# Graph layer with its first weight product put last in TensorE's step, and everything behind SiLU one step later

## Chip, cores and metric

The kernel runs on one core of one Trainium2 chip. The metric is the device time of one execution in microseconds; the kernel before was timed three times. One further execution was recorded by the hardware profiler, and all rows below come from it.

## What is computed

The input is x (8 graphs of 1024 nodes with 128 features) and a dense adjacency matrix per graph. Four blocks follow one another, each added to x: a graph layer, a mixture of 8 experts with two chosen for each node, a second graph layer, and a second expert network. The change touches only the first block and the routing behind it. Cut to that:

```python
x = x + gnn0(layernorm(x), adj)          # the block that is changed
x = x + moe(layernorm(x))                # its routing (top 2 of 8) is made in the same loop
...
def gnn0(x, adj):
    agg = epsilon * x + einsum('bnm,bmd->bnd', adj, x)
    h = einsum('bnd,dh->bnh', agg, W1) + b1            # 128 -> 512, "first product"
    h = silu(h * rsqrt(mean(h * h) + 1e-6) * rms_weight)
    return einsum('bnh,hd->bnd', h, W2) + b2           # 512 -> 128, "second product"
```

## The kernel before

The 8192 nodes are 64 tiles of 128 nodes. The first block ("stage A") is one loop over steps, written out for each engine; in step k each engine runs a list of short stages, and `tile(L)` in that list means "do this for tile k - L, if there is one". So the numbers in `tile(...)` are lags in steps, and the order of the `if` blocks is the order of the instructions in that engine's queue. Engines run ahead of each other only as far as semaphores let them. Tile n takes this way:

- TensorE aggregates it in step n+9 (L1593, 8 products with float32 adjacency). VectorE splits the sum into two float16 halves (L1465 to L1468).
- TensorE transposes them in step n+10 (L1579), ScalarE copies the transposes (L1531), and TensorE makes the first product, 512 wide, later in the same step (L1603, L1604). ScalarE squares and sums it (L1548, `s_sq`).
- GpSimd makes the RMS factor in step n+11 (L1502, L1504, `s_rms`); it waits for `s_sq`.
- VectorE scales by it in step n+12 (L1451, `s_u`), ScalarE applies SiLU (L1535, `s_silu`), TensorE transposes (L1609, `s_st`), ScalarE copies that out (L1552, `s_stc`), all in step n+12.
- TensorE makes the second product in step n+13 (L1615, L1617, `s_y`) and VectorE adds it to x in step n+14 (L1460, `s_x`). There is one PSUM bank for it, so the product of a tile waits until the tile before has been added to x.

Beside this, ScalarE sums a column block of the adjacency for another tile in every step (L1543). VectorE and GpSimd make the layer norm of coming tiles (L1444, L1447, L1509, L1511, L1456) up to step 63.

The routing works on groups of four tiles. Its stages have lags `R_*` and come once in four steps. For a group they are: statistics of the new x on VectorE (`R_STATS`, L457); "Z", GpSimd's power (L526, L528, 4 columns) and then VectorE's normalisation (L471), both in one step (`R_Z`); the transposes of Z in two halves on TensorE (`R_LO`, L477, L559) and ScalarE's copy of them one step later (L549); the logits and the choice of two experts (`R_LG`, `R_PICK`, L567, L480 to L501); the ranks (`R_POS`, L575 to L579, L505 to L519), in the same step as the Z of the next group; and then, for four steps, two scatters in each step by GpSimd (`R_SCAT`, L537).

Three blocks of VectorE work come once: at step T // 2 = 32 the split of the experts' second weights (L641 to L643), and one, two and three steps after the last ranks of a half of the tiles the counts, tables and places (L594 to L635, `route_end_dve`). The counts set `r_pad`, which SyncE waits for before it writes padding rows.

Stage B, the experts, begins at step `B_START` = T + 11 = 75 and is run by the same loop behind what is left of stage A. Its tile j is transposed in step 75 + j (L783), multiplied one step later (L795) and finished in the third (L811, VectorE's L848). SyncE loads and stores for it; between tiles 13 and 20 it also writes the padding of the second half (`pad_expert`, L677, L678). Stages C and D follow.

Of the kernel before, what the change touches and what calls it, by code (L numbers as in the profile page):

```python
# [32 lines left out]
P = 128  # L33
B, N, D = 8, 1024, 128
T = B * N // P
TB = N // P
H0 = 512
HC = H0 // P
# [26 lines left out]
BIAS_ROWS = 96  # L65
# [30 lines left out]
def at_least(eng, sem, n):  # L96

    if n > 0:
        eng.wait_ge(sem, n)
# [13 lines left out]
def build(nc, inp, out):  # L113
    with ExitStack() as ctx:
# [119 lines left out]
        s_y = sem("s_y")  # L234
# [181 lines left out]


        SCATTERS = 2
        R_STATS, R_Z, R_LO, R_LG, R_PICK, R_POS, R_SCAT = 17, 19, 20, 22, 22, 23, 24
        LAG_A = R_SCAT + 2 * RT // SCATTERS - 1  # L420

        def graph_loads(t):
# [933 lines left out]
        def _(dve):  # L1356
# [84 lines left out]
            def emit(tile):  # L1441
                if (t := tile(0)) and t.n >= TB:
                    dve.wait_ge(s_x1 if t.n < 2 * TB else s_x2, 16)
                    V.bn_stats(bnA[:, t.s % 2], row(x, t.n)).then_inc(s_vc, 1)  # L1444
                    dve.wait_ge(s_vc, t.n + 1)
                    settled(dve, s_passed_v)
                    V.bn_aggr(mvA[:, t.s % 4, :], bnA[:, t.s % 2]).then_inc(s_stats, 1)  # L1447
                if t := tile(12):
                    dve.wait_ge(s_rms, t.n + 1)
                    at_least(dve, s_silu, t.n - 1)  # L1450
                    V.scalar_tensor_tensor(u[:, t.s % 2], ps[:, 3 + t.s % 2], rsA[:, t.s % 4, 1:2], rmsw[:],  # L1451
                                           ALU.mult, ALU.mult).then_inc(s_u, 1)
                if (t := tile(1)) and t.n >= TB:
                    dve.wait_ge(s_rstd, t.n + 1)
                    at_least(dve, s_agg, (t.g - 1) * TB)
                    V.tensor_scalar(xn[:, t.s, 0:D], row(x, t.n), mvA[:, t.s % 4, 0:1], rsA[:, t.s % 4, 0:1],  # L1456
                                    ALU.subtract, ALU.mult).then_inc(s_norm, 1)
                if t := tile(14):
                    dve.wait_ge(s_y, t.n + 1)
                    V.tensor_tensor(row(x, t.n), row(x, t.n), ps[:, 6, 0:D], ALU.add).then_inc(s_x, 1)  # L1460
                if t := tile(9):
                    dve.wait_ge(s_agg, t.n + 1)
                    at_least(dve, s_aggt, t.n - 1)
                    for dst in (agg_f, agg_hl[:, t.s % 2, 0]):
                        ins = V.scalar_tensor_tensor(dst, xn[:, t.s, 0:D], epsx[:, 0:1], ps[:, t.s % 2, 0:D], ALU.mult, ALU.add)  # L1465
                    V.tensor_copy(din[:, t.n:t.n + 1], ps[:, t.s % 2, D:D + 1]).then_inc(s_aggv, 1)
                    dve.wait_ge(s_aggv, t.n + 1)
                    V.tensor_tensor(agg_hl[:, t.s % 2, 1], agg_f, agg_hl[:, t.s % 2, 0], ALU.subtract).then_inc(s_agglo, 1)  # L1468

                if is_tile(tile(16), 0):  # L1470
                    prepare_first()
                if is_tile(tile(17), 0):
                    prepare_second()
                if is_tile(tile(18), 0):
                    prepare_third()
                route_dve_stats(dve, tile)
                route_dve(dve, tile)
# [45 lines left out]
        @block.scalar  # L1523
        def _(act):
            S = nc.scalar

            def emit(tile):
                if t := tile(10):
                    act.wait_ge(s_aggt, t.n + 1)
                    at_least(act, s_h, t.n - 1)  # L1530
                    S.copy(aggT[:, t.s % 2], aggT_ps).then_inc(s_aggc, 1)  # L1531
                if t := tile(12):
                    act.wait_ge(s_u, t.n + 1)
                    at_least(act, s_st, t.n - 1)
                    S.activation(su[:, t.s % 2], u[:, t.s % 2], ACT.Silu).then_inc(s_silu, 1)  # L1535
                if t := tile(LAG_DOUT):
                    p, i = t.s // TB, t.s % TB
                    if t.n == 0:
                        for first in s_adj_first:
                            act.wait_ge(first, 16)  # L1540
                    act.wait_ge(s_adj[p], t.g * 8 + 16 - 8 * p)
                    at_least(act, s_dout, t.n)
                    S.activation(junk_n.rearrange("p (a b) -> p a b", b=P), adjT[:, p, :, i * P:(i + 1) * P], ACT.Identity, accum_out=dout[:, t.n:t.n + 1]).then_inc(s_dout, 1)  # L1543
                route_act(act, tile)
                if t := tile(10):
                    act.wait_ge(s_h, t.n + 1)
                    at_least(act, s_rms, t.n - 3)
                    S.activation(junk, ps[:, 3 + t.s % 2], ACT.Square, accum_out=ssA[:, t.s % 4, 0:1]).then_inc(s_sq, 1)  # L1548
                if t := tile(12):
                    act.wait_ge(s_st, t.n + 1)  # L1550
                    at_least(act, s_y, t.n - 1)
                    S.copy(sT[:, t.s % 2], ps[:, 5]).then_inc(s_stc, 1)  # L1552
                route_act_hi(act, tile)
            lagged(emit, T, LAG_A, following=begin_b(emit_b_act))
            lagged(emit_b_act, NT, LAG_B, begun=B_BEGUN, following=begin_c(emit_c_act, prepare_c_act, 2))
            merged(emit_cd_act)

        @block.tensor
        def _(pe):
# [10 lines left out]
            def emit(tile):  # L1570
                if t := tile(10):
                    if is_tile(t, 0):
                        pe.wait_ge(s_const, 16 * len(CONST))
                        pe.wait_ge(s_bias, 5)
                        pe.wait_ge(s_w1, 3)
                    pe.wait_ge(s_agglo, t.n + 1)
                    at_least(pe, s_aggc, t.n)
                    for h in range(2):
                        mm = M.transpose(aggT_ps[:, h], agg_hl[:, t.s % 2, h], ident16[:])  # L1579
                    mm.then_inc(s_aggt, 1)  # L1580
                if t := tile(9):
                    p, i = t.s // TB, t.s % TB
                    if t.n < 4:
                        pe.wait_ge(s_adj_first[min(t.n, 1)], 16)
                    else:
                        pe.wait_ge(s_adj[p], t.g * 8 + 16 - 8 * p)
                    if t.n:
                        pe.wait_ge(s_norm, (t.g + 1) * TB)
                    at_least(pe, s_aggv, t.n - 1)
                    for m in range(TB):  # L1590
                        if t.n == 0:
                            pe.wait_ge(s_norm, m + 1)
                        mm = M.matmul(ps[:, t.s % 2, 0:D + 1], adjT[:, p, i, m * P:(m + 1) * P],  # L1593
                                      xn[:, p * TB + m, :], start=(m == 0), stop=(m == TB - 1))
                    mm.then_inc(s_agg, 1)
                route_logits(pe, tile)
                route_ranks(pe, tile)
                if t := tile(10):
                    pe.wait_ge(s_aggc, t.n + 1)
                    at_least(pe, s_u, t.n - 1)  # L1600
                    bank = ps[:, 3 + t.s % 2]
                    for n, (a, w) in enumerate(((0, 0), (0, 1), (1, 0))):
                        M.matmul(bank, aggT[:, t.s % 2, a], w1[:, w], start=(n == 0), stop=False)  # L1603
                    M.matmul(bank, ones[0:BIAS_ROWS, :], rows[:, 0:H0], start=False, stop=True).then_inc(s_h, 1)  # L1604
                if t := tile(12):
                    pe.wait_ge(s_silu, t.n + 1)
                    at_least(pe, s_stc, t.n)
                    for c in range(HC):
                        mm = M.transpose(ps[:, 5, c * P:(c + 1) * P], su[:, t.s % 2, c * P:(c + 1) * P], ident[:])  # L1609
                    mm.then_inc(s_st, 1)  # L1610
                if t := tile(13):
                    pe.wait_ge(s_stc, t.n + 1)
                    at_least(pe, s_x, t.n)
                    for c in range(HC):
                        M.matmul(ps[:, 6, 0:D], sT[:, t.s % 2, c * P:(c + 1) * P], w2[:, c, :],  # L1615
                                 start=(c == 0), stop=False)
                    M.matmul(ps[:, 6, 0:D], ones[0:BIAS_ROWS, :], rows[:, H0:H0 + D], start=False, stop=True).then_inc(s_y, 1)  # L1617
                if is_tile(tile(17), 0):
                    prepare()
                route_end_pe(pe, tile)  # L1620
                route_transpose(pe, tile)
# [61 lines left out]
```

## Time and profile before

| | |
|---|---|
| median of 3 runs | 891.52 us (891.36 to 892.09) |
| profiled execution, its own time | 890.67 us |
| its span | 888.8 us (1.87 us less than its time) |
| TensorE, matmuls busy | 798.5 us, 90% of the span |
| VectorE busy | 637.7 us, 72% |
| ScalarE busy | 558.7 us, 63% |
| GpSimd busy | 499.4 us, 56% |
| mean granted clock of TensorE | 0.978 of full speed |

Stage A runs from the start to about 331 us for its aggregations, with a tail behind them. In the profile PE is TensorE's matmul queue, PEld its weight loads, DVE VectorE, ACT ScalarE, POOL GpSimd and SP SyncE; L and a number is a line of the kernel. A busy share over the whole span mixes stages with different limits, so the stretches of stage A have to be read by themselves. Step 25 of TensorE begins at 93.62 us in this trace; the aggregation of the last tile, in step 72, begins at 326.96 us.

### The profile page before, as it was taken

The page shows a single profiled execution, that of the slowest core. Times are in us where ns is not written, and L with a number is a line of the kernel's source. Part 1 is how long each engine was busy: PE and PEld are TensorE (multiplying, and loading weights), DVE is VectorE, ACT ScalarE, POOL GpSimd, SP SyncE. Part 2 cuts the span into 40 slices and gives each one's busy share as a digit, 9 for nine tenths or more (in the row PEclk, how much of TensorE's full clock was granted, in tenths as well). Part 3 has the DMA queues.
Part 4 walks back from the last instruction along what each step waited for, and adds up shares of the span by engine and source line. Part 5 has one row for each costly group of instructions (what it writes and reads, how often), then busy time and mean ns, then how long its engine had stood idle before and what let it go on. Part 6 is the DMA issues. An engine that isn't in the chain of part 4 may idle for free.

```text
span 888.8 us, 22506 instructions
## 1 busy us (share of the span) xinstructions
PE 798.5 (90%) x6665; PEld 654.2 (74%) x6665; DVE 637.7 (72%) x2253; ACT 558.7 (63%) x1232; POOL 499.4 (56%) x697
## 2 busy tenths in 40 slices
PE   2999998999789996887999888699999999999997
PEld 2888886888678884655767654378887888788986
DVE  5658888788888776786778992677776777744663
ACT  0747766777566775655676642356667676766674
POOL 2324787888778777386036657776666663211220
PEclk9979999999999999999999999899999999999999
DMA  9713435051409204687888849866787777534454
GB/s 373 300 46 146 184 129 211 32 220 47 194 25 327 78 31 152 188 254 232 243 241 240 243 115 381 300 196 222 245 282 247 260 253 244 169 109 127 124 186 119
DMA packets 107322, 171.40 MB, mean 193 GB/s; under 512 B 10788, under 2 KB 73828, under 8 KB 105668
## 3 DMA queue, kind: packets, MB, share of 16 engines
q1 hardware_dynamic: 99012, 153.18, 51.2%
q0 software_dynamic: 8192, 16.79, 5.9%
q8 instruction: 56, 0.92, 0.4%
q14 instruction: 62, 0.51, 0.2%
HBM read 134.51 MB, written 29.39 MB: 184 GB/s over the span
## 4 chain that ended last, share of the span: by engine, by line
PE 57%; DVE 15%; POOL 12%; issue 8%; DMA 3%; ACT 2%; SPq 1%; DVEq 1%; ACTq 1%; POOLq 0%
PE ps L1298 12%; PE ps L1196 9%; PE ps L1593 6%; PE ps L795 5%; PE ps L811 4%; POOL expert_rows L537 4%; PE ps L1615 3%; PE ps L1288 3%; PE ps L1311 3%; POOL work L1022 3%; PE ps L1603 3%; PE ps L783 2%; PE ps L1609 2%; POOL work L1511 1%; PE ps L1212 1%
## 5 line engine op out<-in xcount | busy, mean ns | idle before, releaser
L1022 POOL DMA_INDIRECT work<-expert_out,work x128 | 143.3, 1120 | 40.8 <-issue 33.7
L537 POOL DMA_INDIRECT expert_rows<-work x128 | 135.9, 1062 | 44.6 <-issue 28.9
L1593 PE MATMUL ps<-work,adjT 128*128 128x129 f32 x1024 | 133.5, 285 | 9.1 <-DVE work L1396 9.1
L1196 PE MATMUL ps<-adjT,work 128*128 128x512 f32 x256 | 126.2, 618 | 11.6 <-DVE work L1063 11.6
L1298 PE MATMUL ps<-tables,espace 128*128 128x128 f32 x1024 | 133.2, 276 | 2.8 <-DVE espace L1244 1.6
L1593 PEld LDWEIGHTS ps<-work,adjT 128*128 128x128 f32 x1024 | 124.3, 197 | 9.1 <-issue 9.1
L1298 PEld LDWEIGHTS ps<-tables,espace 128*128 128x128 f32 x1024 | 124.3, 192 | 3.9 <-issue 1.9
L823 ACT ACTIVATE adjT<-ps,eb 128x512 f32<-128x512 f32 x92 | 58.2, 684 | 56.0 <-PE ps L795 54.2
L1279 ACT ACTIVATE tables<-ps,btab 128x128 f32<-128x128 f32 x256 | 79.7, 366 | 20.5 <-issue 11.6
L1261 POOL TENSOR_SCALAR work<-work 128x1 f32<-128x1 f32 x64 | 17.1, 268 | 129.5 <-DVE work L1248 97.0
L1244 DVE TENSOR_TENSOR espace<-espace,ws 128x512 f32<-128x512 f32 x128 | 82.0, 681 | 10.3 <-DMA espace<-in_wr 10.2
L1196 PEld LDWEIGHTS ps<-adjT,work 128*128 128x128 f32 x256 | 45.0, 195 | 46.7 <-issue 46.1
L795 PE MATMUL ps<-adjT,espace 128*128 128x512 f16 x276 | 70.2, 392 | 8.3 <-issue 8.1
L1535 ACT ACTIVATE work<-work 128x512 f32<-128x512 f32 x64 | 40.4, 632 | 57.6 <-DVE work L1451 57.4
L811 PEld LDWEIGHTS ps<-work,adjT 128*128 128x128 f16 x1104 | 65.4, 98 | 12.5 <-issue 2.0
L1603 PE MATMUL ps<-w,work 128*128 128x512 f16 x192 | 54.2, 392 | 21.1 <-DVE work L1451 20.6
L1615 PE MATMUL ps<-w,work 128*128 128x128 f32 x512 | 68.9, 278 | 2.1 <-DVE x L1460 2.1
L811 PE MATMUL ps<-work,adjT 128*128 128x128 f16 x1104 | 69.3, 219 | 1.2 <-issue 1.1
L1543 ACT ACTIVATE work<-adjT 128x1024 bf16<-128x1024 f32 x64 | 66.8, 1044 | 0.0
L1270 ACT COPY espace<-ps 128x128 f32<-128x128 f32 x64 | 16.8, 263 | 79.3 <-PE ps L1305 79.0
L1615 PEld LDWEIGHTS ps<-w,work 128*128 128x128 f32 x512 | 63.7, 196 | 2.3 <-issue 2.3
L1465 DVE SCALAR_TENSOR_TENSOR work<-work,epsx,ps 128x128 f32<-128x128 f32 (+1 forms) x128 | 38.6, 343 | 36.8 <-PE ps L1593 36.8
(192 smaller groups left out, 1758.4 us busy)
## 6 DMA issues: line engine op xcount, KB each, us to landing
adjT<-in_adjT SPq DMA_DIRECT2D x65, 512.0 KB, 5.1
espace<-in_wr SPq DMA_DIRECT2D x64, 512.0 KB, 4.3
adjT<-in_adjT SPq DMA_DIRECT2D x7, 4096.0 KB, 14.3
adjT<-expert_rows SPq DMA_DIRECT2D x46, 256.0 KB, 2.9
expert_out<-work SPq DMA_DIRECT2D x46, 256.0 KB, 3.6
work<-espace SPq DMA_DIRECT2D x46, 128.0 KB, 3.0
expert_rows<-work SPq DMA_DIRECT2D x18, 256.0 KB, 2.9
espace<-s_out_rows SPq DMA_DIRECT2D x8, 512.0 KB, 5.7
```

The lines of the kernel that those rows point to most:

```text
L537: G.indirect_dma_start(xs_rows, bass.IndirectOffsetOnAxis(slot[:, ring, k, i:i + 1], 0), zhl[:, ring, i, :], None).then_inc(r_scat[phase(t ...
L795: mm = M.matmul(ps[:, 1 + 2 * (t.n % 2) + c, 0:TS], ew1[:, bass.ds(e * 2 + w, 1), c * P:(c + 1) * P].rearrange("p a b -> p (a b)"), zTb[:, ...
L811: mm = M.matmul(ps[:, 5 + t.n % 2, s * D:(s + 1) * D], hhl[:, t.n % 3, a, c * TS + s * P:c * TS + (s + 1) * P], w2t[:, t.n % W2R, k * D:(k ...
L1022: G.indirect_dma_start(yg[:, par, i, k, :], None, y_rows[q], bass.IndirectOffsetOnAxis(places[:, par, i, k:k + 1], 0)).then_inc(c_gath[par ...
L1196: mm = M.matmul(agg, xsC[:, par, m], adjT[:, slot_of(t.g), h * HALF:(h + 1) * HALF, m * P:(m + 1) * P], start=(m == 0), stop=(m == TB - 1))
L1244: V.tensor_tensor(w, w, ws[:, l * HB:(l + 1) * HB], ALU.add).then_inc(d_weff[l], 1)
L1279: ins = S.activation(hD[l][:, t.s % 2, c * P:(c + 1) * P], ps[:, D_H[l], c * P:(c + 1) * P], ACT.Relu, bias=bias)
L1298: mm = M.matmul(ps[:, D_H[l + 1], c * P:(c + 1) * P], wr[:, t.n % WRR, l, k * HE + c * P:k * HE + (c + 1) * P], hD[l][:, t.s % 2, k * P:(k ...
L1543: S.activation(junk_n.rearrange("p (a b) -> p a b", b=P), adjT[:, p, :, i * P:(i + 1) * P], ACT.Identity, accum_out=dout[:, t.n:t.n + 1]). ...
L1593: mm = M.matmul(ps[:, t.s % 2, 0:D + 1], adjT[:, p, i, m * P:(m + 1) * P], xn[:, p * TB + m, :], start=(m == 0), stop=(m == TB - 1))
L1603: M.matmul(bank, aggT[:, t.s % 2, a], w1[:, w], start=(n == 0), stop=False)
L1615: M.matmul(ps[:, 6, 0:D], sT[:, t.s % 2, c * P:(c + 1) * P], w2[:, c, :], start=(c == 0), stop=False)
```

## The change

In TensorE's list the transposes behind SiLU and the second product are moved ahead of the first product, and both get a lag one larger (12 to 13, 13 to 14). In ScalarE's list the copy of those transposes is moved from near the end of the step to the place right behind the copy L1531, ahead of SiLU, and its lag grows from 12 to 13. The addition to x goes from lag 14 to 15, and all seven lags of the routing grow by one, so that `LAG_A` is 28 instead of 27. SiLU, the RMS factor, the square and the first product keep their lags. `B_START` and the step of the experts' weights don't move.

```diff
-        R_STATS, R_Z, R_LO, R_LG, R_PICK, R_POS, R_SCAT = 17, 19, 20, 22, 22, 23, 24
+        R_STATS, R_Z, R_LO, R_LG, R_PICK, R_POS, R_SCAT = 18, 20, 21, 23, 23, 24, 25
@@ VectorE, emit
-                if t := tile(14):
+                if t := tile(15):
                     dve.wait_ge(s_y, t.n + 1)
                     V.tensor_tensor(row(x, t.n), row(x, t.n), ps[:, 6, 0:D], ALU.add).then_inc(s_x, 1)
@@ ScalarE, emit
                     S.copy(aggT[:, t.s % 2], aggT_ps).then_inc(s_aggc, 1)
+                if t := tile(13):
+                    act.wait_ge(s_st, t.n + 1)
+                    at_least(act, s_y, t.n - 1)
+                    S.copy(sT[:, t.s % 2], ps[:, 5]).then_inc(s_stc, 1)
                 if t := tile(12):
                     act.wait_ge(s_u, t.n + 1)
                     at_least(act, s_st, t.n - 1)
...
                     S.activation(junk, ps[:, 3 + t.s % 2], ACT.Square, accum_out=ssA[:, t.s % 4, 0:1]).then_inc(s_sq, 1)
-                if t := tile(12):
-                    act.wait_ge(s_st, t.n + 1)
-                    at_least(act, s_y, t.n - 1)
-                    S.copy(sT[:, t.s % 2], ps[:, 5]).then_inc(s_stc, 1)
                 route_act_hi(act, tile)
@@ TensorE, emit
                 route_logits(pe, tile)
                 route_ranks(pe, tile)
+                if t := tile(13):
+                    pe.wait_ge(s_silu, t.n + 1)
+                    at_least(pe, s_stc, t.n)
+                    for c in range(HC):
+                        mm = M.transpose(ps[:, 5, c * P:(c + 1) * P], su[:, t.s % 2, c * P:(c + 1) * P], ident[:])
+                    mm.then_inc(s_st, 1)
+                if t := tile(14):
+                    pe.wait_ge(s_stc, t.n + 1)
+                    at_least(pe, s_x, t.n)
+                    for c in range(HC):
+                        M.matmul(ps[:, 6, 0:D], sT[:, t.s % 2, c * P:(c + 1) * P], w2[:, c, :],
+                                 start=(c == 0), stop=False)
+                    M.matmul(ps[:, 6, 0:D], ones[0:BIAS_ROWS, :], rows[:, H0:H0 + D], start=False, stop=True).then_inc(s_y, 1)
                 if t := tile(10):
                     pe.wait_ge(s_aggc, t.n + 1)
                     at_least(pe, s_u, t.n - 1)
...
-                if t := tile(12):
...
-                if t := tile(13):
...
                 if is_tile(tile(17), 0):
                     prepare()
```

The two blocks of TensorE that are taken out at the end are those that are put in above, with the lags 12 and 13.

## Rows read from the trace of the kernel before

**Rows 1.** Stretches: length; PE, PEld, DVE, ACT, POOL busy; PEclk, DMA share, GB/s
```profile
174.98:194.23 19.25, 17.92 (x168) 15.93 (x166) 15.49 (x76) 13.82 (x30) 15.88 (x27) 1.00 0.61 242
296.19:313.90 17.71, 17.71 (x168) 15.88 (x166) 12.94 (x63) 13.84 (x30) 13.11 (x21) 1.00 0.31 94
```

**Rows 2.** Waits in 73 to 331 us: engine, line waited for, total, times, longest
```profile
PE ps L1603 <- DVE work L1451: 19.4, 14, 3.3
```

**Rows 3.** Timeline of TensorE: step 25, and step 32's wait; start, us
```profile
93.73 2.00 PE L1593 MATMUL ps<-work,adjT 128*128 128x129 f32 x16
95.57 0.81 PE L1603 MATMUL ps<-w,work 128*128 128x512 f16 x3
96.44 0.60 PE L1609 MATMUL ps<-ident,work 128*128 128x128 f32 x4
96.87 1.06 PE L1615 MATMUL ps<-w,work 128*128 128x128 f32 x8
97.83 0.28 PE L1579 MATMUL ps<-ident,work 128*128 128x128 f16 x2
...
129.03 0.81 PE L1603 MATMUL ps<-w,work 128*128 128x512 f16 x3 [1.34 <-DVE work L1451]
```

**Rows 4.** Timeline of ScalarE in step 25
```profile
94.20 0.63 ACT L1535 ACTIVATE work<-work 128x512 f32<-128x512 f32 x1
94.73 1.05 ACT L1543 ACTIVATE work<-adjT 128x1024 bf16<-128x1024 f32 x1
...
95.77 1.00 ACT L549 COPY work<-ps 128x1024 f16<-128x1024 f16 x1
96.66 0.61 ACT L1548 ACTIVATE work<-ps 128x512 f32<-128x512 f32 x1
97.15 0.21 ACT L1548 ACTIVATION_READ_ACCUMULATOR work<-ps 128x1 f32 x1
97.24 0.59 ACT L1552 COPY work<-ps 128x512 f32<-128x512 f32 x1
```

**Rows 5.** Timeline of GpSimd, steps 30 and 31: RMS factor, then Z
```profile
117.72 0.19 POOL L1502 TENSOR_SCALAR work<-work 128x1 f32<-128x1 f32 x1
...
122.14 0.19 POOL L1502 TENSOR_SCALAR work<-work 128x1 f32<-128x1 f32 x1
...
124.32 1.10 POOL L528 TENSOR_TENSOR work<-work,mhalf 128x4 f32<-128x4 f32 x1
```

**Rows 6.** Timeline of VectorE behind that Z, into step 32
```profile
125.45 1.27 DVE L471 TENSOR_SCALAR work<-x,work 128x128 f32<-128x128 f32 x4 [0.92 <-POOL work L528]
...
129.05 0.28 DVE L1460 TENSOR_TENSOR x<-x,ps 128x128 f32<-128x128 f32 x1
```

**Rows 7.** Timeline of TensorE around its wait in step 55
```profile
245.28 2.00 PE L1593 MATMUL ps<-work,adjT 128*128 128x129 f32 x16
...
249.92 1.44 PE L1603 MATMUL ps<-w,work 128*128 128x512 f16 x3 [2.52 <-DVE work L1451]
...
253.78 2.00 PE L1593 MATMUL ps<-work,adjT 128*128 128x129 f32 x16
```

**Rows 8.** Busy time by stretch, right behind that wait (columns as above)
```profile
250.00:252.00 2.00, 2.00 (x6) 0.97 (x6) 1.47 (x8) 1.66 (x4) 1.66 (x4) 0.50 0.00 0
```

**Rows 9.** Timeline of VectorE: the experts' weights in step 32, and step 33
```profile
130.76 1.48 DVE L641 TENSOR_SCALAR espace<-espace 128x2048 f32<-128x2048 f32 x1
...
135.75 0.29 DVE L1444 BATCH_NORM_STATS2 work<-x 128x6 f32<-128x128 f32 x1
```

**Rows 10.** Timeline of TensorE in the tail, and in stage B
```profile
351.51 0.46 PE L567 MATMUL ps<-rw,work 128*128 128x8 f16 x12 [2.72 <-ACT work L549]
...
420.47 1.03 PE L783 MATMUL ps<-ident,adjT 128*128 128x128 f16 x8 [2.73 <-DMA adjT<-expert_rows]
```

**Rows 11.** Timeline of VectorE in step 84: the counts, then stage B's first copy
```profile
379.47 0.16 DVE L594 TENSOR_TENSOR tables<-ps,ecap 128x8 f32<-128x8 f32 x1
...
381.98 0.69 DVE L835 COPY adjT<-ps 128x1024 f16<-128x1024 f16 x1
```

More of the change, by code:

```diff
@@ L1604, in emit @@
                     M.matmul(bank, ones[0:BIAS_ROWS, :], rows[:, 0:H0], start=False, stop=True).then_inc(s_h, 1)
-                if t := tile(12):
[L1606 to L1610, printed above, removed]
-                if t := tile(13):
[L1612 to L1617, printed above, removed]
                 if is_tile(tile(17), 0):
```

## The prediction

> **What bounds the kernel now.** I read the page first: TensorE is busy 90% of the span, so the first guess is that only its waits can be won. The table by stretches is the next view, because a share over 888.8 us says nothing of stage A. A late group of four steps takes 17.71 us, all of it matmuls; a middle group takes 19.25 us and TensorE works in 17.92 of them [rows 1]. The reader is to see that the second number is a limit from somewhere else. The view of waits names the place: between 73 and 331 us TensorE waits 19.4 us in 14 pieces for VectorE's scaling L1451, ahead of the first product [rows 2]. The timeline then shows what VectorE was doing: it comes late once in four steps, behind the Z step, where it waited 0.92 us for GpSimd's power L528 [rows 6]. GpSimd's own row of steps is 4.42 us long from one RMS factor to the next when it also scatters [rows 5], and 3.28 us from the RMS factor to the end of Z. So in the middle of stage A the limit is a ring: TensorE's first product, ScalarE's square, GpSimd's factor and Z, VectorE's normalisation, and TensorE again. GpSimd's 15.88 busy us of a 19.25 us group, with the gaps between its scatters, fill that ring nearly by themselves [rows 1].
>
> **TensorE's list.** Nothing is added or removed. A step costs aggregation 1.84 us (93.73 to 95.57), first product 0.87 (to 96.44), transposes 0.43 and second product 0.96 with its bias [rows 3]; with the small transposes that is 4.21 us, and the same in the new order. The wait that the change seems made for moves too. Now the first product waits for the scaling (L1451). Then the second product waits first, for the addition of the tile before it (L1460), which VectorE runs behind the scaling in the same step. In step 32 the first product began at 129.03, and the addition ended at 129.33 [rows 3, 6]. The second product could start at about 129.43, 0.40 us later, but stands 0.43 us later in the step. That cancels: by itself the exchange on TensorE is worth nothing, 0 with bounds of 0.2 us per group to either side (3 us in all).
>
> **ScalarE's list.** This is the part that costs. Today ScalarE runs SiLU and the adjacency sum L1543 while TensorE aggregates, and the square starts soon after the first product. In the new list the copy of SiLU's transposes stands ahead of both, and its input comes from TensorE's transposes in the same step, behind the aggregation. So ScalarE stands still during the aggregation, with SiLU, the adjacency sum, the routing copy L549 and the square queued behind. Who waits for the square is GpSimd, at the head of its next step.
>
> Take the step in which L549 runs, and count from its start on TensorE. The transposes' results are there at 0.11 + 1.84 + 0.60 = 2.55 [rows 3]. ScalarE then needs about 0.50 for the copy (estimated from its 0.59 us less the 0.1 by which neighbouring instructions overlap), 0.53 for SiLU, 1.04 for the adjacency sum, 0.89 for L549 and 0.70 for the square with its read (96.66 to 97.36) [rows 4]: the square is done at 6.25, and GpSimd starts at about 6.45 with the 0.2 us that such a hand-over takes. In the trace before, the square ended at 97.36 in a step begun at 93.62: 3.74. It comes 2.5 us later.
>
> From there to TensorE: GpSimd's next step is the Z step, at the earliest 4.42 later, 10.87; Z ends 3.28 after that, 14.15; the addition ends 3.91 us after Z (125.42 to 129.33) [rows 5, 6], 18.06; the second product starts at 18.15. TensorE by itself would be there three steps and 2.4 us later. The late group of 17.71 us has no wait in it [rows 1]; its fourth step is 4.21 long and has the transposes L559 besides, for which I take half of the 0.87 us by which the group exceeds four plain steps, 0.44. So three steps are 13.06, and TensorE is ready at 15.45. It waits 2.7 us, where it waits 1.3 now. A group then takes 17.9 + 2.7 = 20.6 us for 19.25, and GpSimd is no longer full.
>
> Over stage A, by the Z steps of the new count: Z in steps 28 to 52 and 60, 8 groups, 2.7 each, 21.6. Z in step 24 comes before the scatters begin, so GpSimd starts its Z step as soon as the square of the step just before is done: in the same count 6.25 - 0.89 (no L549) + 0.3 (logits) + 0.2 = 5.86 after that step's start, against 10.87 - 4.21 = 6.66, so 0.8 sooner: a wait of 1.9. In step 20 there are no ranks to make either, and 1.0 is left. In step 64 no layer norm of a coming tile is left, 1.0 too. The weights' split in step 32 takes 5.0 us (130.76 to 135.75) [rows 9] and costs 3.33 of it today, since the Z stands a step before and VectorE has slack in between; with the Z in the same step I give it all 5.0. The waits in the steps of the counts (2.52 in step 55 [rows 7] and two shorter, 4.7) stay, and hide the Z of step 56. Sum 35.2 for the 19.4 of now [rows 2], and 0.44 less for the transposes L559 that leave step 72: **+15.3 us**. The bounds: 0, if GpSimd's own fill hides the square, and 18 with the 3 us of TensorE's exchange.
>
> **The clock.** In step 55 a wait of 2.52 us was followed by matmuls at twice their time (1.44 for 0.81) and a granted clock of 0.50, which is 1.2 GHz [rows 7, 8]. The step took 8.50 us: 4.4 of work, 2.52 of wait, 1.6 of slow clock. The wait of 1.34 us in step 32 had no such sequel, its products took 0.81 [rows 3]. My eight waits of 2.7 lie by the size of the slow one, but each stands between full steps of work, and one row is thin. Bounds 0 and 8 x 1.6 = 12.8; between them I take three of the eight, **+4.8 us**.
>
> The Trainium skill ("TensorE: Matmul & The Clock Gate", part on HAM oscillation) warns that waits recurring between bursts can slow the array again after each one. By that rule it would be the upper bound, 12.8; the trace has agreed once in stage A, and it is a rival below.
>
> **The tail.** The lag of the routing lengthens nothing by itself, as stage B still starts in step 75. Two waits are affected. The logits of a late group wait 2.72 us for ScalarE's copy L549, which stands ahead of stage B's GELU, whose input was late because the last second products wait behind a Z [rows 10]. With the routing one step later against stage B, the first expert product goes ahead of that Z, and I expect this wait to go: -2.7. Further on, stage B is held by SyncE, which can write its first padding only behind VectorE's L848 of step 84, and TensorE waits 2.73 us for a load at 420.47 [rows 10]. In the old order VectorE has the counts, 2.51 us (379.47 to 381.98), ahead of that L848 [rows 11]; in the new one they fall in step 85. SyncE can begin that much earlier: -2.5. The padding needs those counts too, but they come directly behind that L848, while SyncE still stores. Together **-5.2 us**, bounds 0 and -8 (a third wait of that size as well). If the routing, one step later, became what stage B waits for, it would be a loss of the size of those waits, +2.7; I don't expect it, as stage B's second half is needed only 14 steps after the last ranks, and GpSimd makes the same two scatters in each step, one step later in its queue.
>
> **Sum.** 890.67 + 15.3 + 4.8 - 5.2 = 905.6 for an execution like the profiled one, which lies 0.85 below the median: 906 us. The stages behind hang on the chain in series, so I pass the difference on in full.
>
> **Rivals.**
> - *Every long wait slows the clock*, 890.7 + 15.3 + 12.8 - 5.2 = 913.6, 914 by the median. For it: the one wait of this size. Against it: the 1.34 us wait didn't.
> - *GpSimd hides the square*: its start in the Z step is set by its own queue, as now, and the copy's new place costs nothing; only the tail's 5.2 is left. 891.5 - 5.2 = 886, faster. For it: the ring is nearly filled by GpSimd's 19.25 us. It decides where the square is done: up to about 4.9 us (6.25 less the 1.4 by which the wait grows) after TensorE's step starts, GpSimd wouldn't notice; I get 6.25.
> - *A smaller loss*: the square is late, but GpSimd makes up part of it in its gaps (19.25 - 15.88 = 3.4 us in a group), with half the stage's cost and no clock: 890.7 + 7.5 - 2.5, about 897.
> - *No change to be seen*: the loss of a few groups and the tail cancel, 891.5.
>
> **Chances.** My forecast (stage A +15, some slow clock) 0.56; clock at each wait 0.16; smaller loss 0.10; no change 0.04; GpSimd hides it 0.14. A measurement of this kernel can tell 0.2%, 1.8 us, from no change. So slower 0.82, same 0.04, faster 0.14. The likeliest case by itself spans 897 to 915 (the clock falls after none to five waits, the tail is worth 0 to -8). The range that leaves out the faster case and the far end of the slow clock is 890 to 917.
>
> **What the changed profile would show.** Right: the square L1548 about 2 us later after the start of TensorE's step; ScalarE's copy L1552 with a long total of waiting for L1609, in each step; TensorE's wait at L1603 gone and a larger one, near 2.7 us once in four steps, at L1615 for L1460; GpSimd with waits for L1548 in the middle of stage A, where it has hardly any now; middle groups of 20.6 us; 1.2 GHz behind some of them; the SyncE wait at about 420 us (now later by the stage's loss) shorter. Wrong: middle groups still at 19.25 with GpSimd full would show the square hidden; waits at L1615 under 1.4 us would show that the chain from the square to Z is shorter than I added up; a tail longer than before would show that the shifted routing holds up stage B.

## The result, and the profile after

| | before | changed |
|---|---|---|
| median | 891.81 us, 4 runs (891.36 to 892.7) | 909.60 us, 4 runs (907.54 to 911.36) |
| ratio | | 1.0203, 95% interval 1.0173 to 1.0232 |
| profiled execution | 890.67, span 888.8 | 909.63, span 907.8 |
| aggregation of the last tile starts (step 72) | 326.96 | 345.91 |
| rest of the span | 561.8 | 561.9 |

The change makes the kernel 2.0% slower, 17.8 us by the medians and 19.0 by the two profiles. The last two rows say where: by these two profiles all of it lies in stage A. What follows is in the order of the argument.

A middle group of four steps, from the view by stretches (length; PE, PEld, DVE, ACT, POOL busy; PEclk, DMA share, GB/s):

```profile
171.80:192.47 20.67, 18.10 (x168) 15.85 (x166) 15.57 (x78) 13.62 (x31) 16.00 (x27) 1.00 0.08 27
```

The work is that of [rows 1], in 20.67 us instead of 19.25; GpSimd is busy as long as before, so it no longer fills the group. TensorE itself is busy 0.18 us longer. Its waits between 73 us and step 72 (engine, line waited for, total, times, longest):

```profile
PE ps L1608 <- DVE x L1460: 32.2, 14, 7.4
PE ps L559 <- DVE tables L596: 0.7, 1, 0.7
PE ps L1608 <- ACT work L1535: 0.6, 1, 0.6
```

The wait for the scaling at the first product [rows 2] is gone. In its place stands one at the second product (L1608 now) for the addition L1460, 32.2 us instead of 19.4. The reason is read from the step in which the copy L549 runs. TensorE's timeline in step 38, and its wait three steps on:

```profile
167.48 0.28 PE L1579 MATMUL ps<-ident,work 128*128 128x128 f16 x2
...
171.47 0.38 PE L1617 MATMUL ps<-rows,ones 96*128 96x512 bf16 x1
...
185.81 1.13 PE L1608 MATMUL ps<-w,work 128*128 128x128 f32 x8 [2.57 <-DVE x L1460]
```

ScalarE in that step (the copy is L1535 now, SiLU L1539, the adjacency sum L1547, the square L1552):

```profile
170.07 0.59 ACT L1535 COPY work<-ps 128x512 f32<-128x512 f32 x1 [1.89 <-PE ps L1602]
170.55 0.63 ACT L1539 ACTIVATE work<-work 128x512 f32<-128x512 f32 x1
171.08 1.05 ACT L1547 ACTIVATE work<-adjT 128x1024 bf16<-128x1024 f32 x1
...
172.12 1.00 ACT L549 COPY work<-ps 128x1024 f16<-128x1024 f16 x1
173.01 0.61 ACT L1552 ACTIVATE work<-ps 128x512 f32<-128x512 f32 x1
173.50 0.21 ACT L1552 ACTIVATION_READ_ACCUMULATOR work<-ps 128x1 f32 x1
```

It stands 1.89 us for the transposes, and then has everything to do at once. The square is done at 173.71, 6.23 us after the step's start at 167.48; the first product, whose square it is, was through at 171.85. In [rows 4] it was 3.74. GpSimd, at the head of its next step and with the Z of the step behind that (which began at 178.35, 4.42 us later):

```profile
173.93 0.19 POOL L1502 TENSOR_SCALAR work<-work 128x1 f32<-128x1 f32 x1 [1.38 <-ACT work L1552]
...
180.66 1.02 POOL L528 TENSOR_TENSOR work<-work,mhalf 128x4 f32<-128x4 f32 x1
```

and VectorE behind Z:

```profile
181.72 1.27 DVE L471 TENSOR_SCALAR work<-x,work 128x128 f32<-128x128 f32 x4 [2.16 <-POOL work L528]
```

GpSimd waits 1.38 us where it never waited in this stretch; VectorE's addition L1460 ends at 185.66. From GpSimd's start the chain to the second product takes 173.93 to 185.81, 11.88 us. The slow clock, behind the same wait in step 61, in TensorE's timeline and in the view by stretches:

```profile
296.51 1.84 PE L1608 MATMUL ps<-w,work 128*128 128x128 f32 x8 [2.58 <-DVE x L1460]
```
```profile
298.00:300.00 2.00, 2.00 (x8) 0.84 (x8) 1.40 (x5) 0.00 (x0) 1.21 (x2) 0.50 1.07 325
```

The eight products take 1.84 instead of 1.13 us at a granted clock of 0.50, 1.2 GHz. The same clock followed the 7.41 us wait of step 33 and the waits of step 53 (2.59 us) and step 49 (1.90 us). Behind that last one the aggregation of step 50, in TensorE's timeline, took 2.71 us instead of 2.00:

```profile
230.43 2.71 PE L1593 MATMUL ps<-work,adjT 128*128 128x129 f32 x16
```

The tail, TensorE's timeline against [rows 10]:

```profile
352.57 1.13 PE L1608 MATMUL ps<-w,work 128*128 128x128 f32 x8 [1.68 <-ACT work L1535]
...
358.66 0.46 PE L567 MATMUL ps<-rw,work 128*128 128x8 f16 x12 [2.19 <-ACT work L549]
...
438.03 0.62 PE L783 MATMUL ps<-ident,adjT 128*128 128x128 f16 x8 [1.65 <-DMA adjT<-expert_rows]
```

There is a new wait for ScalarE's copy, the logits wait 2.19 us where they waited 2.72, and the load is waited for 1.65 instead of 2.73 us. Counted from step 72, that load comes in at 92.1 us instead of 93.5, so 1.4 us are won up to there; they are lost again further on, as the whole span behind step 72 is unchanged.

### The profile page after: what moved, and what is told of

Its sections match the earlier page's. It is cut to its first block, busy times and chain, and to the rows that moved or that the text cites. A ratio compares the mean times of both kernels' runs of the same rounds, so it can differ in the third digit from the quotient of the medians.

```text
span 907.8 us, 22506 instructions
## 1 busy us (share of the span) xinstructions
PE 801.8 (88%) x6665; PEld 653.2 (72%) x6665; DVE 638.0 (70%) x2253; ACT 555.8 (61%) x1232; POOL 500.1 (55%) x697
## 4 chain that ended last, share of the span: by engine, by line
PE 54%; DVE 12%; POOL 12%; issue 10%; ACT 5%; SPq 3%; DMA 3%; ACTq 1%; DVEq 1%; POOLq 0%
PE ps L1298 11%; PE ps L1196 9%; PE ps L1593 6%; POOL work L1022 4%; PE ps L1608 4%; PE ps L795 3%; PE ps L1288 3%; PE ps L1311 3%; PE ps L811 3%; PE ps L1616 3%; DVE work L471 2%; POOL expert_rows L537 1%; PE ps L1602 1%; DMA adjT<-expert_rows 1%; POOL work L528 1%
## 5 line engine op out<-in xcount | busy, mean ns | idle before, releaser
L1608 PE MATMUL ps<-w,work 128*128 128x128 f32 x512 | 72.2, 286 | 38.8 <-DVE x L1460 36.3
L1608 PEld LDWEIGHTS ps<-w,work 128*128 128x128 f32 x512 | 64.3, 197 | 43.5 <-issue 34.9
L1535 ACT COPY work<-ps 128x512 f32<-128x512 f32 x64 | 37.5, 587 | 70.7 <-PE ps L1602 70.7
L1547 ACT ACTIVATE work<-adjT 128x1024 bf16<-128x1024 f32 x64 | 67.0, 1046 | 0.0
L839 DVE TENSOR_TENSOR adjT<-adjT 128x1024 f16<-128x1024 f32 x46 | 56.1, 1219 | 2.0 <-ACT adjT L828 2.0
```

## Experiments

Each kernel was timed against the kernel before on its chip; that kernel's median lay at 890.98, 889.54 and 891.88 us in the three sets, its single runs between 886 and 898.

**The copy's place.** The copy alone is moved, in ScalarE's list:

```diff
                     S.copy(aggT[:, t.s % 2], aggT_ps).then_inc(s_aggc, 1)
-                if t := tile(13):
-                    act.wait_ge(s_st, t.n + 1)
-                    at_least(act, s_y, t.n - 1)
-                    S.copy(sT[:, t.s % 2], ps[:, 5]).then_inc(s_stc, 1)
...
                 route_act(act, tile)
+                if t := tile(13):
+                    act.wait_ge(s_st, t.n + 1)
+                    at_least(act, s_y, t.n - 1)
+                    S.copy(sT[:, t.s % 2], ps[:, 5]).then_inc(s_stc, 1)
                 if t := tile(10):
```

> The changed kernel with one move: ScalarE's copy L1535 of SiLU's transposes stands right ahead of the square again, not ahead of SiLU; all lags and TensorE's order stay as changed. My theory (the copy's place makes the square late): the square is done about 5.0 us after TensorE's step starts instead of 6.25, GpSimd starts at 5.2, and by the same sum as in the prediction TensorE waits 5.2 + 4.42 + 3.28 + 3.91 + 0.1 - 15.45 = 1.5 us in a middle group instead of 2.6; groups of 19.3 to 19.5 us, hardly any slow clock behind single waits, about 895 us. Rival (TensorE's new order, with the second product's wait for the addition ahead of the first product, is what costs): nothing comes back, 908 to 910 us.

Measured: 894.91 us (10 runs, 892.5 to 898.8), ratio 1.0043 (1.0025 to 1.0060). Some 14 to 15 of the 18 us come back with one copy. TensorE's waits in stage A, from the view of waits:

```profile
PE ps L1608 <- DVE x L1460: 23.5, 13, 6.4
```

In a middle group it is 1.61 us (1.5 expected), with steps of 6.50 us where the changed kernel has 7.47, and a group takes 19.71 us (19.3 to 19.5 expected). The square of step 38 is done 5.11 us after the step's start, against 3.74 in the kernel before and 6.23 in the changed one. So TensorE's new order is not the main cost, but it isn't free either: it makes the square later by the first 1.4 us, and the copy's place by the next 1.1. Against expectation a single wait, the 2.40 us of step 56, was still followed by 1.2 GHz.

**TensorE's old order.** The block of the first product goes back ahead of the transposes and the second product in TensorE's list; lags and ScalarE's list are those of the change:

```diff
                 route_ranks(pe, tile)
+                if t := tile(10):
+                    pe.wait_ge(s_aggc, t.n + 1)
+                    at_least(pe, s_u, t.n - 1)
...
                 if t := tile(13):
                     pe.wait_ge(s_silu, t.n + 1)
...
-                if t := tile(10):
...
                 if is_tile(tile(17), 0):
```

> The changed kernel with TensorE's old order (first product, then transposes, then second product), but the new lags, and ScalarE's copy still ahead of SiLU. My theory: the transposes are ready 0.9 us later in the step, so everything behind the copy on ScalarE, the square among it, is later still: the square done at 7.1, GpSimd at 7.3, the wait of TensorE (now at the first product) 7.3 + 4.42 + 3.28 + 3.6 - 15.0 = 3.6 us per middle group instead of 2.6, some 10 us more over stage A and up to 8 more of slow clock: 919 to 928 us. Rival (TensorE's new order costs): it comes back to 890 to 897 us.

Measured: 927.74 us (5 runs, 926.8 to 931.8), ratio 1.0403 (1.0376 to 1.0429). With the old order the change is worse by another 18 us. Its waits in the stretch up to 365 us:

```profile
PE ps L1603 <- DVE work L1451: 32.0, 13, 7.2
PE ps L1603 <- ACT work L1531: 6.3, 14, 0.8
PE ps L567 <- ACT work L549: 3.1, 13, 0.2
```

The middle group's wait is 2.39, not 3.6 us. The rest of the delay shows in the step of the logits: ScalarE is now so late that they wait 0.24 for L549 and the first product 0.40 for L1531, and that step is 5.48 us long instead of 4.55. A group takes 8.84 + 4.21 + 5.48 + 4.56 = 23.1 us where the wait is followed by the slow clock, and 21.45 us where it isn't. The slow clock followed five of the seven waits of 2.39 us here. The sum nearly held in size (2.39 and 0.93 us for 3.6), its place in part not.

**The routing alone.** In the kernel before, one line:

```diff
-        R_STATS, R_Z, R_LO, R_LG, R_PICK, R_POS, R_SCAT = 17, 19, 20, 22, 22, 23, 24
+        R_STATS, R_Z, R_LO, R_LG, R_PICK, R_POS, R_SCAT = 18, 20, 21, 23, 23, 24, 25
```

> The kernel before with the seven lags of the routing one larger and nothing else. It shows the tail and the alignment with the weights' split in step 32 by themselves. By the prediction's terms: the split costs 5.0 instead of 3.3 us (+1.7), one group of transposes leaves step 72 (-0.4), the tail gains 5.2: 888 us. By what the changed kernel's trace shows (the tail's gain was 1.4 us at the first half of stage B and was given back in the second): +1.3 and a tail of about 0, 892 to 894 us.

Measured: 887.25 us (10 runs, 886.5 to 892.5), ratio 0.9984 (0.9956 to 1.0011): not to be told from the kernel before. Its median, 3.7 us below that of the kernel before, lies by the prediction's terms (888) and not by the other sum (892 to 894), but the interval doesn't decide it. The profile shows two parts against each other. Step 72 starts at 329.44, 2.5 later, of which 1.4 were there already at step 21. TensorE's wait in step 33 is this:

```profile
140.06 1.44 PE L1603 MATMUL ps<-w,work 128*128 128x512 f16 x3 [6.24 <-DVE work L1451]
```

That is 1.41 of the ring and 4.8 for the block of 5.0 us [rows 9], as the prediction had it for a Z in the same step. And the span behind step 72 is 556.2 us, 5.6 less than before.

With this run the cost of stage A can be laid out in order. From step 21 to step 72 it lasts 251.9 us in the kernel before, 253.0 with the routing alone, 259.4 with the copy ahead of the square, and 271.4 in the changed kernel. So 1.1 us come with the routing's lags, 6.4 with TensorE's new order and the lags behind SiLU (the copy's place ahead of the square among it), and 12.0 with the copy ahead of SiLU. Without the time that the slow clock cost (3.2, 1.7, 4.3 and 6.7 us in the four profiles) the three parts are 2.6, 3.8 and 9.6 us. In a middle group the wait of TensorE goes from 1.41 to 1.61 us by the first 1.4 us that the square is later, and to 2.58 by the next 1.1: the first delay is nearly all taken up by the time that GpSimd needs anyway, the second passes on almost in full.

**The array kept busy.** In the changed kernel, TensorE gets 16 transposes of a constant ahead of the wait. They write to a half bank that nobody reads, so the output isn't touched:

```diff
+        FILL, FILL_FROM, FILL_TO = 16, 11, 47
...
                 if t := tile(14):
+                    if t.n % RT == 3 and FILL_FROM <= t.n <= FILL_TO:
+                        for f in range(FILL):
+                            M.transpose(ps[:, t.s % 2, 2 * P + (f % 2) * P:2 * P + (f % 2 + 1) * P], ident[:], ident[:])
                     pe.wait_ge(s_stc, t.n + 1)
```

> The changed kernel with 16 transposes of a constant that nobody reads, put ahead of the second product's wait in one step of four, for tiles 11 to 47, where TensorE waits 2.6 us anyway (about 1.8 us of work inside the wait). Theory of the slow clock: the two single waits of 2.6 us that were followed by matmuls at 1.2 GHz no longer are, 2 to 4.5 us come back, 905 to 908 us, and the runs lie closer together than the 907.5 to 911.4 of the changed kernel. Rival (the slow stretches are hidden in the ring anyway, or come from something else than idleness): 909 to 910 us as before.

Measured: 903.12 us (4 runs, 900.0 to 903.8), ratio 1.0120 (1.0088 to 1.0152), with 160 matmul instructions more. The same place in step 61 as shown above, in TensorE's timeline (the second product is L1612 here) and by stretches:

```profile
296.45 1.13 PE L1612 MATMUL ps<-w,work 128*128 128x128 f32 x8 [0.84 <-DVE x L1461]
```
```profile
298.00:300.00 2.00, 2.00 (x23) 1.76 (x22) 1.34 (x5) 0.95 (x3) 1.54 (x4) 1.00 1.13 354
```

Step 61 takes 7.47 instead of 9.12 us, step 53 8.29 instead of 9.74, and steps 49 and 50 together 10.98 instead of 12.65: a slow stretch behind a single wait costs 1.45 to 1.65 us, and work in the wait keeps it off. In steps 53 and 61 that is more than chance, as all three profiles with this wait left idle (two more follow below) were slow there. Of these 4.8 us 1.7 are left at step 72 (344.18): this execution was 2.1 us later at step 20 already, ahead of the first of these transposes, and the stretches around steps 33 and 57 are longer by 0.7 and 0.6 us. The 7.41 us wait of step 33, of which the transposes fill 1.8, is still followed by the slow clock. The kernel won 6.5 us where 2 to 4.5 were expected, and its runs lie as far apart as those of the changed kernel (3.8 us), where I had expected them closer. The rest lies behind step 72 (557.2 against 561.9), where the two programs don't differ. What it is stays open.

**Second profiles.** To see how much of the span behind step 72 is chance, both kernels were run once more, and the changed one with the copy late in the tail alone:

```diff
-                if t := tile(13):
+                if (t := tile(13)) and (t.n < 59):
...
                 route_act(act, tile)
+                if (t := tile(13)) and (t.n >= 59):
+                    act.wait_ge(s_st, t.n + 1)
+                    at_least(act, s_y, t.n - 1)
+                    S.copy(sT[:, t.s % 2], ps[:, 5]).then_inc(s_stc, 1)
                 if t := tile(10):
```

> The changed kernel, with ScalarE's copy ahead of SiLU up to tile 58 and right ahead of the square from tile 59 on (from step 72). Stage A's ring is left as changed; only the tail differs. In the trace of the changed kernel the tail has two waits from this copy's place, 1.7 us at the second product and a part of 2.2 us at the logits. Theory (the tail's forecast gain of 5.2 us was lost to them): 2 to 4 us less than the changed kernel, 905 to 908. Rival (the tail of one profile is a matter of how stage B's transfers land; the spans behind step 72 lay between 556 and 566 us in nine profiles): no difference to the changed kernel that the interval shows.

> The changed kernel once more, on the same chip as the run above and with a second profile. Stage A is held to by its waits (2.6 us per middle group, step 72 at about 346 us, give or take 2 for the slow clock); the span behind step 72, 561.9 in the first profile, will differ by 1 to 5 us if it is a matter of how the transfers land, and by less than 1 if it is set by the order.

> The kernel before, a second profile: step 72 at 327 us again (give or take 1 to 2), the span behind it different from 561.8 by 1 to 5 us if the tail is a matter of how the transfers land.

Measured, on one chip: copy late in the tail 906.48 us (4 runs, 905.3 to 907.4; ratio 1.0169, 1.0123 to 1.0215), changed again 910.60 (4 runs, 908.9 to 914.3; ratio 1.0228, 1.0175 to 1.0281), before again 891.73 (one run). The runs of the first two don't overlap: the copy's place in the last steps alone is worth about 4 us by the medians of four runs each, and 3.0 by the spans behind step 72. The logits' wait falls from 2.19 to 1.39 us; the wait of 1.68 at the second product stays as long as it was, now for the addition L1460. In stage A the waits repeat to 0.02 us, with step 72 at 346.74 (changed), 346.82 (copy late in the tail) and 328.60 (before; 1.4 of the 1.6 us that it is later are slow clock in steps 33 and 34). The span behind it was 561.8, 558.8 and 561.2 us. So the twins of one kernel agree within 0.6 us there, against the 1 to 5 that I expected. But two of the kernels below that do the same behind step 72 differ by 5.0 (560.8 and 565.8), and two others by 4.4 (556.7 and 561.1), so one figure of this kind proves little. The slow clock moved: in both of these changed kernels it followed the wait of step 45, where the first profile had none (granted clock 0.50 from 209 to 211 us in the changed kernel again), and not that of step 49, where the first profile had it. Each of the three profiles has four such stretches behind the eight waits next to a Z, so their number doesn't explain by itself why the runs of the changed kernel lie between 907 and 914 us. Over whole executions the mean granted clock goes with the time, from 0.979 in the shortest of its eight runs to 0.961 in the longest.

**Taking VectorE's block off the ring.** The run with the routing alone pointed at a version better than both kernels: routing later, and VectorE's one-time blocks not behind a Z. The core of the edit:

```diff
-            if step == T // 2:
-                expert_weights_dve(dve)
+            for part in range(4):
+                if step == 33 + 4 * part:
+                    expert_weights_dve(dve, part)
```

The four parts are the scaling, the copy to float16, and the subtraction for four experts each. With the later routing they stand in steps 34, 38, 42 and 46. "Places" is `route_back_dve` of the first half of the tiles, three steps later.

> The kernel before with VectorE's 5.0 us block of step 32 (the split of the experts' weights) cut into four pieces of 1.1 to 1.5 us in steps 33, 37, 41 and 45, where VectorE waits 1.4 us for TensorE anyway; nothing of the change. Theory (VectorE's blocks behind a Z are paid in full on the ring, and the wait slows the clock): the wait of 3.33 us and 1.7 us of slow clock go, the pieces cost 0 to 0.5 us each: 886 to 888 us against some 891 of the kernel before. Rival (the ring makes up for such a block over the next steps): no change.

> The seven routing lags one larger (as in the run with them alone) and the same four pieces in steps 34, 38, 42 and 46. In the run with the lags alone the wait of step 33 was 6.24 us, 4.8 of it the block, and its step had 2.3 us of slow clock. Theory: both go, 7 us, less 0 to 2 for the pieces: 881 to 884 us. Rival: no better than the kernel before with the pieces spread, 886 to 888.

> As the kernel before with the four pieces, and the places of the first half of the tiles (2.3 us of VectorE) made in step 57 instead of 54. Theory: the 2.52 us wait of step 55 and its 1.6 us of slow clock shrink by about 3 us, 1 us of it comes back in step 57: 884 to 886 us. Rival: the ring's wait only moves to the next Z, 886 to 888.

> Routing lags one larger, the four pieces, and the places of the first half three steps later: 879 to 883 us if the parts add up; about 884 if the places only move their wait.

| kernel | median, runs | ratio to before (95%) | step 72 | rest of the span |
|---|---|---|---|---|
| pieces spread | 889.15 us, 12 | 0.9975 (0.9952 to 0.9998) | 324.23 | 560.8 |
| routing later, pieces spread | 885.37, 11 | 0.9940 (0.9914 to 0.9966) | 324.04 | 556.7 |
| pieces and places spread | 888.53, 12 | 0.9970 (0.9947 to 0.9993) | 323.57 | 565.8 |
| all three | 883.83, 7 | 0.9906 (0.9871 to 0.9941) | 324.87 | 561.1 |

All gained less than I expected. The big wait went, but the pieces don't hide: in the first of these kernels the two steps behind each of the first two pieces are 5.09 and 4.95 us long instead of 4.51 and 4.40, about 1.1 us per piece and 0.8 for the later ones, 3.8 us in all. A part comes back at the next Z, where TensorE waits 0.90 instead of 1.33 us. A group with a piece in it takes 19.96 or 19.65 us for 19.25, so the four pieces cost 2.2 of the 5.0 us net. The ring needs VectorE at other places than behind Z too. Moving the places gave nothing that the intervals show. What the routing's lag gives shows best here, by two pairs of kernels on one chip that differ in it and in the step of the pieces: 889.15 and 885.37, 888.53 and 883.83, so 3.8 and 4.7 us less with the later routing. In both pairs step 72 is no more than 1.3 us apart, and the gain lies behind it (4.1 and 4.7 us). The version with all three is the fastest of the study, 0.9% below the kernel before; its interval overlaps that of the one without the places.

## Why the prediction held, and where it missed

Forecast 906 us (890 to 917), slower with 0.82; measured 909.6. By its own steps, in the profiled executions, +14.9 was forecast and +19.0 found:

| term | forecast | found |
|---|---|---|
| square done after the start of the step with L549 | 6.25 us | 6.23 |
| GpSimd's start | 6.45 | 6.45 |
| wait in a middle group | 2.7 | 2.57 to 2.59 |
| middle group | 20.6 | 20.67 |
| wait of step 33, with the weights' block | 7.7 | 7.41 |
| waits of stage A more than before | +15.8 | +13.3 |
| slow clock | +4.8 | +3.5 |
| TensorE's own time | 0, within 3 | +2.6 |
| before step 21 | none | -0.5 |
| step 72 | +20.1 | +18.95 |
| the tail | -5.2 | +0.1 |

- **The ring held.** The chain from ScalarE's late square over GpSimd and Z to the second product is where the time went, and moving the copy alone gave most of it back. The rival in which GpSimd's fill hides the square is refuted by GpSimd's wait of 1.38 us in front of the square, the rival of a smaller loss by groups of 20.67. The rival in which every long wait slows the clock is refuted as well: of the six waits of 2.57 to 2.59 us two were followed by 1.2 GHz in the first profile and three in the two others. With the waits of steps 33 and 49 it is four of the eight that were counted in the forecast, for the three that I took. A slow stretch costs 1.45 to 1.65 us behind a wait of this size (1.6 forecast) and 1.9 behind that of step 33. The Trainium skill ("TensorE: Matmul & The Clock Gate", on HAM oscillation) has the array slow down again after idle gaps that recur; this case shows it for some waits of 1.90 to 2.59 us, and for none of 1.3 to 1.7, and the gaps of the page's example are longer than these.
- **A reading that was wrong.** The prediction says that the trace before had shown the slow clock once in stage A, behind the only wait of this size. It had shown it twice: the wait of 3.33 us in step 33 was followed by it too, by stretches of the kernel before:

```profile
138.00:140.00 2.00, 2.00 (x9) 1.52 (x8) 1.69 (x11) 2.00 (x4) 1.70 (x2) 0.50 0.15 43
```

Step 33 was 1.7 us longer for it. So both waits above 2.5 us had been followed by it, and the rival deserved more than the prediction's argument gave it. A slip besides: the terms for the square add up to 6.21 us, not 6.25.
- **Terms of stage A that were off.** The wait behind the Z of step 20 (1.0 forecast) did not come, that of step 25 was 1.55 for 1.9, steps 48 and 49 had 0.39 and 1.90 for 2.7, step 65 had 0.65 for 1.0, and step 57 had 0.91 where I had given none. Waits after step 21 sum to 33.5, against 20.2 of the same kind before (19.4 at L1603 and 0.8 at L559). The clock found is the surplus of steps 33 (1.9), 49 and 50 (1.7), 53 (1.45) and 61 (1.65) over the same steps without it, 6.7 us for 3.2 before. Of what is left to 18.95, -0.5 lies ahead of step 21, and 2.6 is TensorE's own: 0.18 us more of busy time in each of some thirteen groups, inside the bound that I gave for its list.
- **The tail is the step that failed.** I forecast -5.2 from the routing's shift (-2.7 for the logits' wait, -2.5 for SyncE's earlier start), as if the rest of the change stood still there, and found +0.1. The shift alone did show a span shorter by 5.6 behind step 72 in its one profile, and the two pairs of kernels above give it 3.8 and 4.7 us by their medians. In the changed kernel this is missing. The logits' wait didn't go, it was 2.19 us, and the load's wait fell by 1.1 us. One cause is shown: the copy's place holds up ScalarE in the last steps too, and moving it for the last tiles alone took 0.8 us off that wait and gave 4 us back by the medians. It was the very effect that I had charged to stage A and forgot behind step 72. It is not so clear in every profile: with the copy ahead of the square everywhere the span behind step 72 was 561.4 us, in an execution that was the longest of its ten. How much of the remainder is the second product's extra step in front of stage B, how much the slow clock there, and how much the landing of transfers, stays open.
- **The errors had opposite signs** (stage A 1.2 us too high, tail 5.3 too low), so the sum came closer than its parts.
- **The resolution** was stated too fine: single runs of the kernel before spread over 886 to 898 us, and its medians over 889.5 to 891.9, so that 10 runs still left an interval of 0.2 to 0.3% to either side.

## What to carry to other kernels

When a stage is moved within an in-order queue, ask for every instruction behind it who waits for that one; here TensorE's new order cost it little, since GpSimd's own work took up most of the later square, and the copy's new place on ScalarE, ahead of work that was ready, cost 14 to 15 of 18 us. A delay that stays inside another engine's fill is nearly free; what goes beyond it is paid in full. In a kernel whose engines hand over in a ring, add up the ring from the slowest step of the period (here the one with the extra copy), not from the mean, and do the same sum again for the drain, where the same instruction stands in another surrounding. A block of one engine that comes once is paid nearly in full if it stands behind the ring's latest hand-over (4.8 of 5.0 us here), and at less than half if it is spread in pieces.

## What the runs showed of the hardware

- The same wait was followed by 1.2 GHz in some places and executions and not in others: the wait of step 45 (2.57 us) in two profiles of three, that of step 49 (1.90 us) in the third; the 2.51 us wait of step 56 in the run with the routing alone was not, the 2.40 us wait of step 56 with the copy ahead of the square was. Sixteen transposes that nobody reads, put into the wait, kept the granted clock at 1.00 in steps 53 and 61, for 1.45 and 1.65 us.
- Pieces of VectorE work of 1.1 to 1.5 us, put into steps in which it waits 1.4 us for TensorE, still lengthened the two steps behind them by 0.8 to 1.1 us; net of what came back at the next Z they cost 0.4 to 0.7 us each. A wait on one engine is not free time if the engine's result behind it is what the ring waits for.
